# Top-two experts: the second half's gates chosen between the first products, and GpSimd's products from a later chunk on

## Time and profile before

| what | value |
|---|---|
| median of 3 runs | 614.7 us (612.15 to 614.9) |
| the profiled execution's own time | 620.95 us |
| its span | 619.1 us |
| busy in the span: TensorE / VectorE / ScalarE / GpSimd | 550.3 / 348.2 / 310.3 / 269.9 us |
| mean granted TensorE clock | 0.933 |

### The profile page before, as it was taken

How to read it: one execution, slowest core, us unless ns; L and a number is a source line. 1 busy time by engine, 2 the same in 40 slices (tenths; PEclk the granted TensorE clock), 3 DMA queues, 4 the chain that set the end, 5 groups by cost and what they waited for, 6 DMA issues and landing times.

```text
span 619.1 us, 12937 instructions
## 1 busy us (share of the span) xinstructions
PE 550.3 (89%) x5429; PEld 306.7 (50%) x5429; DVE 348.2 (56%) x624; ACT 310.3 (50%) x450; POOL 269.9 (44%) x226
## 2 busy tenths in 40 slices
PE   8789999999889889699988969995699977899986
PEld 3357667676644743533463646453132354555452
DVE  2667667677528734303856494569878560002873
ACT  6565666666548728137853682473143800004760
POOL 2048877777305089144320740610567751112420
PEclk9799999999979869699978989996799989999997
DMA  8500000000000003850000000069900288880003
GB/s 333 250 2 3 3 1 2 3 2 3 3 0 1 1 18 88 201 128 1 1 18 1 0 1 2 0 118 203 205 21 1 58 205 204 195 187 14 0 1 137
DMA packets 16329, 40.42 MB, mean 65 GB/s; under 512 B 2320, under 2 KB 7568, under 8 KB 15888
## 3 DMA queue, kind: packets, MB, share of 16 engines
q1 hardware_dynamic: 16272, 39.60, 25.0%
HBM read 9.53 MB, written 2.10 MB: 19 GB/s over the span
## 4 chain that ended last, share of the span: by engine, by line
PE 49%; DVE 17%; ACT 10%; POOL 9%; SPq 6%; issue 6%; DMA 2%; DVEq 0%; ACTq 0%; POOLq 0%
PE psum L187 7%; SPq L1574 6%; POOL arena L539 6%; PE psum L195 5%; PE psum L572 4%; POOL arena L547 3%; PE psum L869 3%; ACT rs L221 3%; PE psum L1262 3%; PE psum L1246 2%; PE psum L1609 2%; PE psum L331 2%; ACT sq L215 2%; DVE x_sb L816 1%; PE psum L977 1%
## 5 line engine op out<-in xcount | busy, mean ns | idle before, releaser
L539 POOL TENSOR_TENSOR arena<-arena,small 128x1024 f32<-128x1024 f32 x32 | 60.9, 1903 | 58.1 <-DVE small L505 58.1
L237 DVE TENSOR_TENSOR xn<-psum,rs 128x512 f32<-128x512 f32 x56 | 38.7, 691 | 71.5 <-ACT rs L223 71.0
L187 PE MATMUL psum<-x_sb,ep 128*128 128x512 f32 x128 | 67.8, 621 | 0.8 <-DMA x_sb<-in_x 0.8
L195 PE MATMUL psum<-sq,ep 128*128 128x512 f32 x128 | 66.2, 600 | 1.0 <-ACT sq L215 1.0
L1609 PE MATMUL psum<-arena,w_sb 128*32 128x512 f16 (+2 forms) x752 | 53.9, 386 | 10.6 <-DMA arena<-dft_sb 9.0
L215 ACT ACTIVATE sq<-psum 128x512 f32<-128x512 f32 x64 | 37.7, 588 | 49.3 <-PE psum L187 49.3
L500 DVE TENSOR_TENSOR arena<-psum,bias_nm 128x1024 f32<-128x1024 f32 x32 | 39.2, 1225 | 29.2 <-PE psum L331 29.2
L726 POOL TENSOR_TENSOR arena<-xn,arena 128x512 f16<-128x512 f32 x24 | 27.8, 1160 | 49.6 <-DVE arena L751 49.6
L442 ACT ACTIVATE arena<-arena 128x1024 f32<-128x1024 f32 x32 | 33.8, 1057 | 28.6 <-POOL arena L539 28.4
L221 ACT ACTIVATE rs<-psum,ep 128x512 f32<-128x512 f32 x64 | 43.7, 683 | 8.0 <-PE psum L195 7.8
L1609 PEld LDWEIGHTS psum<-arena,w_sb 128*32 128x32 f16 x752 | 29.5, 97 | 29.6 <-issue 10.5
(11 more groups left out here) (271 smaller groups left out, 1115.3 us busy)
## 6 DMA issues: line engine op xcount, KB each, us to landing
arena<-xn SPq DMA_DIRECT2D x16, 512.0 KB, 9.0
arena<-dft_sb SPq DMA_DIRECT2D x14, 268.0 KB, 5.3
lp<-in_late SPq DMA_DIRECT2D x1, 2706.5 KB, 17.0
arena<-xn SPq DMA_DIRECT2D x18, 130.0 KB, 2.4
arena<-dft_sb SPq DMA_DIRECT2D x7, 334.2 KB, 5.6
arena<-in_rel SPq DMA_DIRECT2D x1, 2048.0 KB, 11.3
out<-x_sb SPq DMA_DIRECT2D x4, 512.0 KB, 2.9
x_sb<-in_x SPq DMA_DIRECT2D x3, 512.0 KB, 6.4
```

The source lines that it names most:

```text
L187: nc.tensor.matmul(bank[j % 4], e_("centre"), ch(x_sb, j), start=True, stop=True).then_inc(sem("ln_cen"), 1)
L195: nc.tensor.matmul(bank[4 + j % 2], e_("mean32"), ch(sq, j % 2), start=True, stop=True).then_inc(sem("ln_var"), 1)
L539: nc.gpsimd.tensor_tensor(s, s, a_mx[:, 16 * (u % 4):16 * (u % 4) + 16].unsqueeze(2).to_broadcast([128, 16, N]), ALU.subtract).then_inc(se ...
```

```diff
-        pool_z = [n for n in range(E2, NZ) if n % 3 == 2]
+        pool_z = [n for n in range(2 * E2, NZ) if n % 3 == 2]
...
-            for _ in choose(2):
-                pass
+            third = choose(2)
             for n in range(NZ):
                 j, m = divmod(n, E2)
                 if n not in pool_z:
...
                     v_.tensor_tensor(zs[n % 8], bank[n % 4], ch(xrep[m % B], j), ALU.mult).then_inc(sem("g_z"), 1)
+                if n % 2 and n < 2 * E2:
+                    next(third, None)
+                    next(third, None)
                 if j and m == 5:
                     finish(dve, j - 1)
```

## The result

The kernel after took 627.04 us (median of 4 runs, 623.72 to 632.47), the kernel before 614.8 us (4 runs, 612.15 to 617.46): ratio 1.0182, interval 1.013 to 1.0235. The forecast was 620.4 us, in 616.8 to 623.8.

What follows compares the result with a forecast made beforehand. It took VectorE to bound the gated experts until about 443 us and a full TensorE after that. 614.7 us plus 5.8 us of delay behind GpSimd's late gates gave 620.5; predicted 620.4 us, range 616.8 to 623.8.

Steps and rivals of the forecast that it cites:

- The bound: Gated experts: VectorE holds everything up until about 443 us, then TensorE is full, 4.99 of 5.00 us, winning back perhaps 0.3 us.
- The 5.4 us by which the first product was to start sooner: Gated experts on VectorE: the first product starts at about 434.3 us; if all of it were kept, 609.3 us.
- The sum of the stage, 5.8 us: Expert stage: experts 16 to 19 reach the second of them 5.8 us later, and TensorE cannot win this back.
- the step that gave GpSimd all of it: GpSimd builds the late gates before multiplying, so experts 16 to 19 stand from about 453.2 to 459.0 us: 5.8 us later.
- The chain to product 17: GpSimd starts the second half's gates at about 452.2, ends at 457.7 and finishes product 17 1.28 us later, near 459.0.
- the shorter list of GpSimd does not help: Taking three products from GpSimd gains nothing, as it is late for its first product of the third chunk.
- the sum of the whole, 614.7 + 5.8: Whole kernel: the time before plus the expert stage's delay gives 620.5 us; predicted 620.4 us, range 616.8 to 623.8.
- a microsecond at most: Thinner stretch from 434 to 459 us: a lower granted clock could add a microsecond.

## Why the direction was right and the size and the range were not

The main cause of the slowdown is in the expert stage: from the last addition of the router's bias to the next normalisation's first matmul the kernel after took 55.58 us in both of its traces, the kernel before 49.73 and 50.32 us. I call this the stretch. The cause is VectorE's lost head start. In the program order of the change a product stands ahead of the first step of the choice, so VectorE idles for 3.98 us in which it used to choose, then alternates two jobs, and ends the choice 21.4 us into the stretch instead of 9.5 us. With four of the steps put back ahead of the first product the stretch took 51.09 us: 4.49 of the 5.3 to 5.9 us were gone. The first comparison shows 12.2 us; the rest of it goes with the granted clock of the runs and with the scatter of the kernel before, as the last point says.

- **The bound, that TensorE is full behind the first products and gives nothing back, was right.** At the end of the experts 16 to 19 the kernel after was 5.69 us late, at the end of the stretch 5.85 us. The 5.4 us by which the first product was to start sooner (5.0 us within the stretch) brought nothing.
- **The sum of the stage, 5.8 us, was right, but the step that gave GpSimd all of it failed in part.** The chain to product 17, GpSimd's first, came as forecast: I had it end 28.7 us into the stretch, and it ended at 28.2 us. But I had TensorE stand 5.8 us in front of that product, and it had come late itself: VectorE's two jobs had already held the experts 12 to 15 back by 3.35 us (2.75 us against the second trace of the kernel before). The trace shows a wait of 1.29 us for GpSimd, and the experts 16 to 19 took 3.38 us from start to end instead of 1.03 us: 2.35 us, not 5.8 us, were lost there. With GpSimd's list begun at product 26, so that its late gates cost nothing, the stretch was 53.78 us: 1.8 us went, although VectorE then had three products more. That product 17 waits for GpSimd's own building of the gates is so: ScalarE had copied its gate by 450.21 us, and GpSimd began the product at 454.14 us, behind the last of those operations. The Trainium skill (PSUM — Partial Sum Buffer, section "Engine vs sequencer instructions") calls the queues of ScalarE, VectorE and GpSimd strict FIFO; this trace agrees, with those 3.93 us.
- **That the shorter list of GpSimd does not help was wrong for the kernel as it was changed.** The interleaving with the old list took 63.32 us in the stretch, with the new one 55.58 us. The list alone, with all steps of the choice ahead as before, took 51.05 us: it costs little there, and is needed only because the interleaving makes GpSimd late.
- **The step that failed is the sum of the whole, 614.7 + 5.8, with its range: it put the granted clock of the stages that do not change at nothing.** The forecast gave the clock a microsecond at most, and only in the thinner part of the stretch, where it did not come: from 434 to 459 us the clock was 0.86 before and after. The kernel before alone ran from 609.96 us at a mean clock of 0.953 to 630.76 us at 0.915 (over all kernels 4.8 us for 0.01); its two traces differ by 9.1 us in the span and by 0.59 us in the stretch. The four runs of the comparison had 0.933, 0.932, 0.915 and 0.922, a mean of 0.9255; 52 runs of the kernel before had 0.9358. By that slope the difference goes with 5.0 us. A further 3 us come from the kernel before, whose four runs had a median of 614.8 us, against a mean of 617.75 us in those 52. A fit over 96 runs of six kernels, with one slope for the clock and one level for each kernel, puts the kernel after 4.4 us above the kernel before at equal clock. Together the three make 12.4 us, against the 12.2 us measured; as the fit contains the four runs, this is an account of the difference and no test of it. Run again, the kernel after had 624.14 us against 618.84 us, a ratio of 1.0065 (0.9999 to 1.0131). A range of 3.5 us to either side was too narrow for four runs that scatter like that, and the page of the kernel before had shown as much: its profiled execution took 620.95 us, against the median of 614.7 us from which the sum starts.

The 4.4 us at equal clock (3.5 to 5.3) lie below the 5.3 to 5.9 us of the stretch. A longer stretch can lower the mean clock itself, but over the stretch it was 0.89 before and 0.89 after, so as an estimate from these windows and the slope this hides 0.2 us only. The same fit over only the 61 runs that enter the ratios has 5.2 us (4.2 to 6.3), which agrees with the stretch. Whether the changed kernel also draws low clocks more often elsewhere stays open: its second set of 12 runs had a mean of 0.932, the 23 runs of the kernel before beside them 0.934, which does not tell it from chance.

## What to carry to other kernels

Work that is spread between other work does not become free: ask what the engine did in the time that it used to do it, and who waits for its last step. Put as many steps ahead of the first product as fit into the time until that product can start, and look at what an engine in program order has queued behind the late result. When runs of one kernel differ by more than the change is worth, compare the stretch between two marks in the traces, and the times at equal granted clock.

## What the hardware showed that I had not expected

- The same program on one core took 609.96 to 630.76 us, and the mean granted clock of TensorE, 0.953 to 0.915, goes with it. The point at which the stage is reached moved with it: the last addition of the router's bias came at 425.39 us in one trace and at 439.12 us in another, behind the same work (the kernel before, and the changed kernel with four steps ahead of the first product), with a granted clock over the first 425 us of 0.95 and 0.92.
- Inside the stretch, where waits on VectorE and GpSimd set the pace, two traces of the kernel after agree to 0.01 us (55.58 us in both), while two of the kernel before differ by 0.59 us, by the moment at which the clock rises after the idle time: the experts 0 to 3 took 1.36 us in one, at a mean clock of 0.78 in the three microseconds around them, and 1.92 us in the other, at 0.56.
- With the steps interleaved and GpSimd's list as it was, TensorE stood idle for 6.90 us, and the clock stayed at 0.50, the lower level of 1.2 GHz, until about 466 us: experts that take 1.03 us at the full clock took 3.14 us, part of that waiting for GpSimd's next product. The long wait was thus followed by slow work, and cost more than its own length.
